# Layer 0: the attention's reciprocal behind the first kept products, and the first down product ahead of the first spread

## The chip, the cores and the metric

The kernel runs on all 8 cores of one Trainium2 chip. Each core has five engines that run side by side: TensorE (PE, matrix products into PSUM), VectorE (DVE), ScalarE (ACT), GpSimd (POOL) and SyncE (SP, which issues the DMAs here). They meet only at semaphores. Every core computes all of layer 0, with which this document deals, and its own share of the tokens in layer 1; the program is the same on each. The metric is the device time in microseconds of the slowest core.

## The reference

Two transformer layers over 2048 tokens of 256 features. The change lies in layer 0, which computes, from the normed input `xn`,

```python
# attention with a linear kernel, 16 heads of 16
qp = elu(q) + 1.0
kp = elu(k) + 1.0
kv = einsum('bhsd,bhse->bhde', kp, v)
z = einsum('bhsd,bhd->bhs', qp, kp.sum(axis=2))[..., None]
attn = einsum('bhsd,bhde->bhse', qp, kv) / (z + EPS)
out = attn @ o_w.T + o_b
# feed-forward, 1024 wide; of each four neighbouring h the two largest magnitudes are kept
h = silu(xn @ w_gate) * (xn @ w_up)
h_sparse = h * (position in top_k(|h| in groups of 4, 2))
x = x + out + h_sparse @ w_down
```

Layer 1 (softmax attention with 16 heads of 128, and a mixture of 16 experts) follows and is left as it is.

## The kernel before

All of layer 0 is written by hand, engine by engine, in the order in which each engine is to run it; there is no scheduler. The 2048 tokens are taken as four chunks of 512 columns (`n` = 0 to 3), the 1024 inner columns of the feed-forward as eight units of 128 (`i` = 0 to 7), and four units make a group, since the four members of a top-2-of-4 choice lie in four units. Each full-precision product is made of three matmuls of high and low parts (`PARTS`): a value x is split into a high part (rounded, written by ScalarE) and a low part (x minus the high part, written by VectorE or GpSimd).

One unit of the feed-forward passes through these steps, all named as in the code:

- `gate_up(n, i)` on TensorE (L396): two halves of six matmuls, the gate into one PSUM bank, the up product into the next. Three pairs of banks go round (`pair`, `bank_free`): each user waits until the user three places earlier has been read. So `gate_up(0, 7)` waits for `member(0, 4)`, `gate_up(1, 0)` for `member(0, 5)`.
- `silu(n, i)` on ScalarE (L631), once the gate half is there. It writes one of two places of `sg` and so waits for the member two units earlier.
- `member(n, i)` on VectorE (L927): silu times up, into `hh`.
- `magnitude(n, i)` on ScalarE (L639): the absolute value.
- `compare(g)` (L932, three instructions), `count(g)` (L943 and L946, eight instructions on bf16 values) and `keep(g)` (L953, four instructions) on VectorE: which two of four are kept, for group g = 2n or 2n + 1.
- `kept_hi` on ScalarE (L647) and `kept_lo` on GpSimd (L836), four instructions each: the parts of the kept products, into `hsh` and `hsl`.
- `down(n, s)` on TensorE (L426): 48 matmuls of a chunk's group s.

The attention of layer 0 runs in between. Its denominators for all four chunks are computed at once. TensorE leaves z in a PSUM bank, ScalarE adds the epsilon and writes it into `zr` (L738, semaphore `z_eps`), VectorE takes its reciprocal in place (L1063, `z_rdy`), ScalarE makes a high part `zrh` and a masked copy `zlow` (L743, L744), and VectorE combines them into `zparts` (L1067, `zr_lo`). Then `spread(n)` on TensorE (L488, two matmuls) spreads a chunk's denominators over the heads' columns, `divide(n)` on VectorE (L958) multiplies the query features by them, `divided_hi` on ScalarE (L652, into `ath`) and `divided_lo` on GpSimd (L840) split the result, and `project(n)` on TensorE (L439, 24 matmuls) multiplies it with the folded output weights `moh`, `mol` into the same banks as `down`. `mol` is written on VectorE (L1070).

`room` is one large SBUF buffer whose columns are named many times over. `zr` and `zlow` lie in columns 8704 to 9728. These belong to `hsl` (8704 to 10752), the low parts of the kept products. That is why GpSimd's `kept_lo(0)` waits for `zr_lo`: it may write there only when the denominators have been used. The staging places of the weights are `stg`, at 0, 1024 and 10752.

## Time and profile before

| | |
|---|---|
| time, median of 3 runs | 565.14 us (565.07 to 565.27) |
| the profiled execution's own time | 565.13 us |
| its span, slowest core (core 3) | 563.0 us (cores 560.6 to 563.0) |
| granted TensorE clock | 0.999 to 1.000 on all cores |
| TensorE busy | 540.9 us, 96% of the span |
| VectorE busy | 343.3 us, 61% |
| ScalarE busy | 291.1 us, 52% |
| GpSimd busy | 175.1 us, 31% |

The span is the time from the first to the last instruction on the slowest core; the time has 2.1 us more. Times in rows are microseconds from the start of the span. All rows here are of core 3. A row of the order of time stands for one or more like instructions in a row; where it ends in a bracket, the engine stood idle for so long before it, and the bracket names what released it. The matmuls are pipelined: a row of TensorE lasts longer than the distance to the next start. An instruction of VectorE starts up to 0.09 us before the one ahead of it has ended.

### The profile page before, as it was taken

What the parts mean: (1) busy time and instruction counts of PE and PEld (TensorE: products, weight loads), DVE (VectorE), ACT (ScalarE), POOL (GpSimd) and SP (SyncE); (2) the same over time, 40 slices, a digit from 0 to 9 for tenths busy, and PEclk for the clock granted to TensorE, in tenths of its full rate; (3) what the DMA queues carried; (4) which work ended last, traced back from release to release, by engine and by line L of the source; (5) the groups of instructions that cost most, each with busy time, mean ns of one, the idle gap of its engine ahead of it and who ended that gap; (6) DMA issues with size and microseconds to landing.
All of it is one profiled execution on the core that took longest, in us unless ns stands there. A gap on an engine that the chain in (4) does not pass through costs nothing.

```text
span 563.0 us, 9443 instructions; the slowest of 8 cores (560.6 to 563.0 us)
## 1 busy us (share of the span) xinstructions
PE 540.9 (96%) x3622; PEld 491.6 (87%) x3622; DVE 343.3 (61%) x717; ACT 291.1 (52%) x552; POOL 175.1 (31%) x100
## 2 busy tenths in 40 slices
PE   3999989999999999899999999999999999999997
PEld 2788767887987989788999999989999999999997
DVE  5977598579579579864555555555444455413573
ACT  2687343375375376844544444444444445684572
POOL 0077903551252271663110000000000000489790
PEclk9999999999999999999999999999999999999999
DMA  8522000000010012004011000000001003268860
GB/s 169 177 80 89 6 0 1 1 6 1 0 44 0 2 43 76 5 14 125 2 37 38 1 2 0 1 2 1 0 3 38 1 1 112 80 177 182 246 188 20
DMA packets 13902, 27.78 MB, mean 49 GB/s; under 512 B 2449, under 2 KB 7074, under 8 KB 13858
## 3 DMA queue, kind: packets, MB, share of 16 engines
q1 hardware_dynamic: 13858, 27.18, 17.2%
q8 instruction: 29, 0.48, 0.3%
q14 instruction: 15, 0.12, 0.1%
HBM read 26.64 MB, written 0.28 MB: 48 GB/s over the span
## 4 chain that ended last, share of the span: by engine, by line
PE 64%; DVE 15%; DMA 6%; ACT 6%; POOL 4%; issue 3%; SPq 1%; DVEq 0%; ACTq 0%; POOLq 0%
PE ps L1394 17%; PE ps L1366 16%; PE ps L396 6%; PE ps L1382 5%; DMA cst<-ctab 3%; PE ps L426 3%; PE ps L359 2%; PE ps L1476 2%; POOL w0l L1696 2%; DMA acc_f<-in_x 2%; DVE room_f L932 2%; PE ps L1486 2%; POOL acc_r L1696 2%; PE ps L510 2%; PE ps L439 2%
## 5 line engine op out<-in xcount | busy, mean ns | idle before, releaser
L1696 POOL TENSOR_TENSOR w0l<-estg,w0h 128x1024 fp32r<-128x1024 f32 (+1 forms) x14 | 29.6, 2135 | 223.8 <-ACT w0h L1583 223.8
L1708 DVE TENSOR_REDUCE mx<-ps 128x1 f32<-128x1024 f32 (+7 forms) x48 | 43.5, 913 | 67.8 <-PE ps L1366 66.6
L1394 PE MATMUL ps<-room_r,w0l 128*128 128x256 f32 x272 | 76.9, 283 | 0.0
L1394 PE MATMUL ps<-acc_r,w0h 128*128 128x256 f32 x272 | 76.9, 283 | 0.0
L1394 PE MATMUL ps<-room_r,w0h 128*128 128x256 f32 x272 | 76.9, 283 | 0.0
L1556 ACT ACTIVATE w0h<-ps 128x512 fp32r<-128x512 f32 x68 | 37.4, 596 | 59.0 <-PE ps L1382 58.9
L1549 ACT ACTIVATE qp_f<-ps,nb 128x1024 f32<-128x1024 f32 (+7 forms) x48 | 41.1, 864 | 49.7 <-DVE nb L1718 44.8
L396 PE MATMUL ps<-xTh,w0h 128*128 128x512 f32 x128 | 51.2, 400 | 2.0 <-DVE room_f L927 2.0
L1394 PEld LDWEIGHTS ps<-acc_r,w0h 128*128 128x128 f32 x272 | 52.1, 191 | 0.5
L1394 PEld LDWEIGHTS ps<-room_r,w0h 128*128 128x128 f32 x272 | 52.1, 191 | 0.5
L1394 PEld LDWEIGHTS ps<-room_r,w0l 128*128 128x128 f32 x272 | 52.1, 191 | 0.0
L1738 DVE TENSOR_TENSOR w0l<-ps,w0h 128x512 fp32r<-128x512 f32 x68 | 43.7, 684 | 11.4 <-ACT w0h L1556 11.3
L1366 PE MATMUL ps<-xTh,room_r 128*128 128x512 f32 (+2 forms) x160 | 50.5, 374 | 0.0
L396 PE MATMUL ps<-xTl,w0h 128*128 128x512 f32 x128 | 49.9, 390 | 0.0
L396 PE MATMUL ps<-xTh,w0l 128*128 128x512 f32 x128 | 49.9, 390 | 0.0
L426 PE MATMUL ps<-w0h,room_r 128*128 128x256 f32 x224 | 41.5, 283 | 0.9 <-POOL room_r L836 0.9
L836 POOL TENSOR_TENSOR room_r<-hh_f,room_r 128x512 fp32r<-128x512 f32 x16 | 22.7, 1450 | 48.3 <-ACT room_r L647 35.1
L1382 PE MATMUL ps<-ident,qp_f 128*128 128x128 f32 x272 | 36.1, 274 | 1.0 <-DVE w0l L1738 1.0
L426 PEld LDWEIGHTS ps<-w0h,room_r 128*128 128x128 f32 x224 | 35.4, 192 | 1.6 <-issue 1.3
L1382 PEld LDWEIGHTS ps<-ident,qp_f 128*128 128x128 f32 x272 | 31.1, 140 | 6.2 <-issue 2.7
L631 ACT ACTIVATE sg_f<-ps 128x512 f32<-128x512 f32 x32 | 18.8, 591 | 30.7 <-PE ps L396 30.7
L1366 PEld LDWEIGHTS ps<-xTh,room_r 128*128 128x128 f32 x160 | 29.1, 188 | 3.9
(282 smaller groups left out, 1513.4 us busy)
## 6 DMA issues: line engine op xcount, KB each, us to landing
qp_f<-in_wexp SPq DMA_DIRECT2D x16, 384.0 KB, 5.9
estg<-in_wexp SPq DMA_DIRECT2D x9, 384.0 KB, 5.2
room_f<-in_w SPq DMA_DIRECT2D x6, 512.0 KB, 3.5
estg<-in_wv SPq DMA_DIRECT2D x4, 512.0 KB, 10.5
estg<-in_wo SPq DMA_DIRECT2D x4, 512.0 KB, 4.5
acc_f<-in_x SPq DMA_DIRECT2D x3, 512.0 KB, 12.3
room_f<-in_w SPq DMA_DIRECT2D x4, 256.0 KB, 6.2
room_f<-in_wk SPq DMA_DIRECT2D x2, 512.0 KB, 5.3
```

What stands on the lines that cost most here:

```text
L396: e = nc.tensor.matmul(ps[:, pair("gate", n, i) + g, :], w[a][:, o:o + P], x[b][:, k, cols(n)], start=c == 0, stop=c == 5)
L426: e = nc.tensor.matmul(ps[:, t // 2, (t % 2) * D:(t % 2 + 1) * D], hs[a][:, j, t * P:(t + 1) * P], w[b][:, o:o + D], start=s == 0 and t % ...
L631: nc.scalar.activation(sg[:, i % 2, :], ps[:, pair("gate", n, i), :], ACT.Silu).then_inc(sg_rdy, 1)
L836: nc.gpsimd.tensor_tensor(hsl[:, k, :], hh[g % 2][:, k, :], hsh[:, k, :].bitcast(F32), ALU.subtract).then_inc(hs_lo, 1)
L1366: e = nc.tensor.matmul(flat(a, a + w), place(qk[x], j, g)[:, k, :], xT[y][:, k, tok:tok + w], start=n == 0, stop=n == 5, skip_group_check= ...
L1382: e = nc.tensor.transpose(ps[:, turned(c), k * P:(k + 1) * P], pr[i % 2][:, t * P:(t + 1) * P], ident[:])
L1394: e = nc.tensor.matmul(ps[:, 6 + u % 2, 0:D], pt[a][:, t, :], xn[b][:, t - at, :], start=t == at and k == 0, stop=t == at + j and k == 2)
L1549: nc.scalar.activation(pr[i % 2][:, a:b], flat(a, b), ACT.Exp, bias=nb[:, i % 2, k:k + 1], scale=SCALE, accum_out=rs[:, i, x:x + 1]).then_ ...
L1556: nc.scalar.activation(pth[:, c * TC:(c + 1) * TC, :], ps[:, turned(c), :].rearrange("p (t x) -> p t x", x=P), ACT.Copy).then_inc(pt_hi, 1)
L1696: nc.gpsimd.tensor_tensor(b, staged(k), a.bitcast(F32), ALU.subtract).then_inc(w_lo, 1)
L1708: nc.vector.tensor_reduce(mx[:, i % 2, x:x + 1], flat(a, b), AX.X, ALU.max).then_inc(mx_rdy, 1)
L1738: nc.vector.tensor_tensor(ptl[:, c * TC:(c + 1) * TC, :], ps[:, turned(c), :].rearrange("p (t x) -> p t x", x=P), pth[:, c * TC:(c + 1) * ...
```

## The change

Nothing is added or removed; instructions change places, one wait goes, and one buffer moves.

- `zr` and `zlow` move from columns 8704 to 9728 of `room` to columns 10752 to 11776, the third staging place of the weights. `kept_lo(0)` no longer waits for `zr_lo`.
- On VectorE the reciprocal stands behind `member(0, 5)` and `mol`, not ahead of `member(0, 4)`; `zparts` stands behind `member(0, 7)`. `member(1, 0)` and `divide(0)` stand between `compare(1)` and `count(1)`, not behind `count(1)`.
- On ScalarE `silu(0, 5)`, `silu(0, 6)` and `kept_hi(0, 0)` stand ahead of the two copies that need the reciprocal, and these stand behind `silu(0, 7)`.
- On TensorE `down(0, 0)` stands ahead of `spread(0)`.

```diff
--- before.py
+++ after.py
@@ -193,12 +193,12 @@
         wqst = room[:, 11776:12288]
 
         moh, mol = [x[:, OFF_Q:OFF_Q + KT * D].rearrange("p (k o) -> p k o", k=KT) for x in (wh, wl)]
-        zr = room[:, 8704:9216]
+        zr = room[:, 10752:11264]
         zrh, zparts = [x[:, OFF_K:OFF_K + CH] for x in (wh, wl)]
         headed = resid[:].rearrange("p a b -> p (a b)")[:, 0:D + 2]
         heads = headed[:, 0:D].rearrange("p (k x) -> p k x", k=KT)
         is_low, sign = headed[:, D:D + 1], headed[:, D + 1:D + 2]
-        zlow = room[:, 9216:9728]
+        zlow = room[:, 11264:11776]
 
         q2l = [wh[:, 1024:2048], wl[:, 1024:2048], roomr[:, 10752:11776], ath[:].rearrange("p k c -> p (k c)")]
         wkr = [ksum[:].rearrange("p t d -> p (t d)"), hh0[:].rearrange("p s c -> p (s c)")[:, 1024:2048], room[:, 0:1024], room[:, 1024:2048]]
@@ -555,8 +555,8 @@
             gate_up(0, 6)
             gate_up(0, 7)
             gate_up(1, 0)
+            down(0, 0)
             spread(0)
-            down(0, 0)
             for n in range(1, NCH):
                 if n >= 2:
                     gate_up(n, 0)
@@ -739,16 +739,16 @@
             act.wait_ge(mo_ps, 1)
             nc.scalar.activation(moh.rearrange("p k o -> p (k o)"), ps[:, 0, :], ACT.Copy).then_inc(mo_hi, 1)
             silu(0, 4)
+            silu(0, 5)
+            silu(0, 6)
+            kept_hi(0, 0)
+            magnitude(0, 4)
+            magnitude(0, 5)
+            silu(0, 7)
             act.wait_ge(z_rdy, 1)
             nc.scalar.activation(zrh, zr, ACT.Copy).then_inc(zr_hi, 1)
             nc.scalar.activation(zlow, zr, ACT.Copy, scale=is_low).then_inc(zr_hi, 1)
-            silu(0, 5)
-            magnitude(0, 4)
-            kept_hi(0, 0)
-            silu(0, 6)
-            magnitude(0, 5)
             magnitude(0, 6)
-            silu(0, 7)
             magnitude(0, 7)
             for n in range(1, NCH):
                 if n >= 2:
@@ -830,7 +830,6 @@
             def kept_lo(g):
                 if g == 0:
                     pool.wait_ge(mo_ps, 1)
-                    pool.wait_ge(zr_lo, 1)
                 for k in range(4):
                     pool.wait_ge(hs_hi, g * 4 + k + 1)
                     nc.gpsimd.tensor_tensor(hsl[:, k, :], hh[g % 2][:, k, :], hsh[:, k, :].bitcast(F32), ALU.subtract).then_inc(hs_lo, 1)
@@ -1059,19 +1058,21 @@
             member(0, 3)
             compare(0)
             count(0)
-            dve.wait_ge(z_eps, 1)
-            nc.vector.reciprocal(zr, zr).then_inc(z_rdy, 1)
             member(0, 4)
             keep(0)
-            dve.wait_ge(zr_hi, 2)
-            nc.vector.scalar_tensor_tensor(zparts, zrh.bitcast(F32), sign, zlow, ALU.mult, ALU.add).then_inc(zr_lo, 1)
             member(0, 5)
             dve.wait_ge(mo_hi, 1)
             nc.vector.tensor_tensor(mol.rearrange("p k o -> p (k o)"), ps[:, 0, :], moh.rearrange("p k o -> p (k o)").bitcast(F32),
                                     ALU.subtract).then_inc(mo_lo, 1)
+            dve.wait_ge(z_eps, 1)
+            nc.vector.reciprocal(zr, zr).then_inc(z_rdy, 1)
             member(0, 6)
             member(0, 7)
+            dve.wait_ge(zr_hi, 2)
+            nc.vector.scalar_tensor_tensor(zparts, zrh.bitcast(F32), sign, zlow, ALU.mult, ALU.add).then_inc(zr_lo, 1)
             compare(1)
+            member(1, 0)
+            divide(0)
             count(1)
             for n in range(1, NCH):
                 g = 2 * n - 1
@@ -1079,10 +1080,8 @@
                     compare(g)
                     turned_lo(n - 2)
                     count(g)
-                member(n, 0)
-                if n == 1:
-                    divide(0)
                 if n >= 2:
+                    member(n, 0)
                     keep(g, [0, 1])
                     query_lo(n - 2)
                     keep(g, [2, 3])
```

VectorE from `count(0)` (L943, L946) on. L927 is a member, L953 keep, L1063 the reciprocal, L1067 `zparts`, L1070 `mol`; before:

```order
L943 TENSOR_TENSOR room_f<-room_f 128x512 x4
L946 TENSOR_TENSOR room_f<-room_f 128x512 x4
L1063 RECIPROCAL room_f<-room_f 128x512
L927 TENSOR_TENSOR room_f<-sg_f,ps 128x512
L953 SCALAR_TENSOR_TENSOR hh_f<-room_f,hh_f 128x512 x4
L1067 SCALAR_TENSOR_TENSOR w0l<-w0h,resid,room_f 128x512
L927 TENSOR_TENSOR room_f<-sg_f,ps 128x512
L1070 TENSOR_TENSOR w0l<-ps,w0h 128x512
L927 TENSOR_TENSOR room_f<-sg_f,ps 128x512 x2
```

The same place in the changed kernel, where lines are one less (L926 a member, L952 keep) and the reciprocal is L1068, `zparts` L1072, `mol` L1065:

```order
L942 TENSOR_TENSOR room_f<-room_f 128x512 x4
L945 TENSOR_TENSOR room_f<-room_f 128x512 x4
L926 TENSOR_TENSOR room_f<-sg_f,ps 128x512
L952 SCALAR_TENSOR_TENSOR hh_f<-room_f,hh_f 128x512 x4
L926 TENSOR_TENSOR room_f<-sg_f,ps 128x512
L1065 TENSOR_TENSOR w0l<-ps,w0h 128x512
L1068 RECIPROCAL room_f<-room_f 128x512
L926 TENSOR_TENSOR room_f<-sg_f,ps 128x512 x2
L1072 SCALAR_TENSOR_TENSOR w0l<-w0h,resid,room_f 128x512
```

The reciprocal has moved behind two members, keep and `mol`, and `zparts` behind two more members.

VectorE from `compare(1)` (L932) on, with `divide(0)` at L958 and `divide(1)` at the end; before:

```order
L932 TENSOR_TENSOR room_f<-room_f 128x512
L943 TENSOR_TENSOR room_f<-room_f 128x512 x4
L946 TENSOR_TENSOR room_f<-room_f 128x512 x4
L927 TENSOR_TENSOR hh_f<-sg_f,ps 128x512
L958 TENSOR_TENSOR qp_f<-qp_f,ps 128x2x512
L953 SCALAR_TENSOR_TENSOR room_f<-room_f 128x512 x4
L927 TENSOR_TENSOR hh_f<-sg_f,ps 128x512
L958 TENSOR_TENSOR qp_f<-qp_f,ps 128x2x512
```

The same place in the changed kernel (L931 compare, L942 and L945 count, L957 divide):

```order
L931 TENSOR_TENSOR room_f<-room_f 128x512
L926 TENSOR_TENSOR hh_f<-sg_f,ps 128x512
L957 TENSOR_TENSOR qp_f<-qp_f,ps 128x2x512
L942 TENSOR_TENSOR room_f<-room_f 128x512 x4
L945 TENSOR_TENSOR room_f<-room_f 128x512 x4
L952 SCALAR_TENSOR_TENSOR room_f<-room_f 128x512 x4
L926 TENSOR_TENSOR hh_f<-sg_f,ps 128x512
L957 TENSOR_TENSOR qp_f<-qp_f,ps 128x2x512
```

The eight instructions of `count(1)` have moved behind `divide(0)`, so that they and the four of `keep(1)` follow each other without anything between.

TensorE at the end of `gate_up(1, 0)` (L396), `spread(0)` (L488) and the start of `down(0, 0)` (L426), with the semaphores waited for; before:

```order
L396 MATMUL ps<-xTh,w0l 128x512
L488 MATMUL ps<-w0l,hdb 128x512 [waits a_h_rdy,a_zr_lo,a_hd_rdy]
L488 MATMUL ps<-w0l,hdb 128x512
L426 MATMUL ps<-w0h,room_r 128x256 [waits a_hs_hi,a_w_lo,a_hs_lo,a_mo_lo,a_z_eps]
L426 MATMUL ps<-w0l,room_r 128x256
```

The same place in the changed kernel:

```order
L396 MATMUL ps<-xTl,w0h 128x512
L396 MATMUL ps<-xTh,w0l 128x512
L426 MATMUL ps<-w0h,room_r 128x256 [waits a_hs_hi,a_w_lo,a_hs_lo,a_mo_lo,a_z_eps]
L426 MATMUL ps<-w0l,room_r 128x256
L426 MATMUL ps<-w0h,room_r 128x256 x2
```

`spread(0)`, and with it the wait for `zparts`, has moved behind the 48 matmuls of `down(0, 0)`.

## Rows read from the trace of the kernel before

**Rows 1.** Waits of TensorE over the whole run: us in total, times, longest
```profile
PE ps L325 <- DVE room_f L892: 7.9, 1, 7.9
PE ps L396 <- DVE room_f L927: 2.0, 2, 1.4
```

**Rows 2.** Order of time, TensorE: start us, us, engine, line, operation, count [idle before]
```profile
73.06 0.39 PE L396 MATMUL ps<-xTh,w0h 128*128 128x512 f32 x1
...
75.78 0.39 PE L396 MATMUL ps<-xTh,w0h 128*128 128x512 f32 x1
...
80.11 0.47 PE L396 MATMUL ps<-xTh,w0h 128*128 128x512 f32 x1 [1.45 <-DVE room_f L927]
...
83.67 0.50 PE L396 MATMUL ps<-xTh,w0h 128*128 128x512 f32 x1 [0.58 <-DVE room_f L927]
...
88.30 0.35 PE L426 MATMUL ps<-w0h,room_r 128*128 128x256 f32 x1 [0.94 <-POOL room_r L836]
...
94.12 0.40 PE L396 MATMUL ps<-xTh,w0h 128*128 128x512 f32 x1
...
97.62 0.50 PE L396 MATMUL ps<-xTh,w0h 128*128 128x512 f32 x1
...
100.88 0.35 PE L439 MATMUL ps<-w0h,ath 128*128 128x256 f32 x1 [0.23 <-POOL qp_r L840]
...
106.56 0.28 PE L426 MATMUL ps<-w0h,room_r 128*128 128x256 f32 x1
```

**Rows 3.** Order of time, VectorE, 76 to 98 us
```profile
76.07 3.34 DVE L1063 RECIPROCAL room_f<-room_f 128x512 f32<-128x512 f32 x1
...
87.67 3.84 DVE L932 TENSOR_TENSOR room_f<-room_f 128x1536 bf16<-128x1536 f32 x3 [0.76 <-ACT room_f L639]
91.54 1.43 DVE L943 TENSOR_TENSOR room_f<-room_f 128x512 bf16<-128x512 bf16 x4
...
94.23 0.68 DVE L927 TENSOR_TENSOR hh_f<-sg_f,ps 128x512 f32<-128x512 f32 x1
94.83 1.22 DVE L958 TENSOR_TENSOR qp_f<-qp_f,ps 128x1024 f32<-128x1024 f32 x1
95.96 2.49 DVE L953 SCALAR_TENSOR_TENSOR room_f<-room_f 128x512 f32<-128x512 bf16 x4
```

**Rows 4.** Order of time, GpSimd, 83 to 101 us
```profile
83.16 5.00 POOL L836 TENSOR_TENSOR room_r<-hh_f,room_r 128x512 fp32r<-128x512 f32 x4 [13.16 <-DVE w0l L1067]
97.28 3.46 POOL L840 TENSOR_TENSOR qp_r<-qp_f,ath 128x1024 fp32r<-128x1024 f32 x1 [9.12 <-ACT ath L652]
```

**Rows 5.** Order of time, ScalarE, 71 to 98 us
```profile
71.90 0.60 ACT L631 ACTIVATE sg_f<-ps 128x512 f32<-128x512 f32 x1 [0.79 <-PE ps L396]
79.45 0.63 ACT L743 ACTIVATE w0h<-room_f 128x512 fp32r<-128x512 f32 x1 [6.95 <-DVE room_f L1063]
...
81.59 2.18 ACT L647 ACTIVATE room_r<-hh_f 128x512 fp32r<-128x512 f32 x4
...
96.14 1.06 ACT L652 ACTIVATE ath<-qp_f 128x1024 fp32r<-128x1024 f32 x1 [8.02 <-DVE qp_f L958]
```

**Rows 6.** Order of time, VectorE and GpSimd, 115 to 120 us
```profile
115.71 1.29 DVE L953 SCALAR_TENSOR_TENSOR hh_f<-room_f,hh_f 128x512 f32<-128x512 bf16 x2
...
115.99 2.16 POOL L836 TENSOR_TENSOR room_r<-hh_f,room_r 128x512 fp32r<-128x512 f32 x1 [10.27 <-ACT room_r L647]
...
118.11 2.54 POOL L836 TENSOR_TENSOR room_r<-hh_f,room_r 128x512 fp32r<-128x512 f32 x2
...
118.64 1.40 DVE L877 BATCH_NORM_STATS2 bst<-acc_f 128x6 f32<-128x256 f32 x4
```

**Rows 7.** Order of time, VectorE and GpSimd, 51 to 57 us
```profile
51.77 2.17 DVE L1034 TENSOR_TENSOR ksum_f<-ksum_f,room_f 128x1024 f32<-128x1024 f32 x1
...
53.01 3.20 POOL L814 TENSOR_TENSOR w0l<-room_f,w0h 128x1024 fp32r<-128x1024 f32 x1
...
53.98 2.77 DVE L1037 TENSOR_TENSOR ksum_f<-ksum_f 128x512 f32<-128x512 f32 x1
```

## The prediction

> **What bounds the kernel now.** I read the waits of TensorE over the run first, then its order of time between 73 and 107 us, then VectorE, GpSimd and ScalarE in that stretch, and at last two places where VectorE and GpSimd meet. TensorE is busy 96% of the span, and its waits are few and short [rows 1]: what a change can give is what TensorE waits. In the changed stretch it waits four times [rows 2]: 1.45 us ahead of gate_up(0, 7), 0.58 us ahead of gate_up(1, 0), 0.94 us ahead of down(0, 0) and 0.23 us ahead of project(0). The chain behind these waits is one of VectorE and GpSimd. The reciprocal of 3.34 us stands ahead of member(0, 4) [rows 3], and gate_up(0, 7) needs the PSUM pair that this member frees. GpSimd's kept_lo(0) starts only at 83.16, when zparts is written, and its last of four ends at 88.16 [rows 4]; down(0, 0) starts at 88.30.
>
> How much the stops cost is read from whole blocks. Two unhindered gate blocks start at 73.06 and 75.78 [rows 2], 2.72 us a block. The next would start at 78.50 and starts at 80.11. From 78.50 to the start of project(0) at 100.88 are 22.38 us. The work in it: four gate blocks, 4 x 2.72 = 10.88; down(0, 0), 94.12 - 88.30 = 5.82; two spreads, each (97.62 - 94.12) - 2.72 = 0.78 [rows 2]. Sum 18.26, so 4.1 us are stops and their refilling of the pipeline.
>
> **The reciprocal behind member(0, 4), keep(0), member(0, 5).** VectorE's count(0) ends so that the next instruction starts at 76.07 [rows 3]. That is now member(0, 4): start to start 0.60 (94.23 to 94.83), done by 76.75. gate_up(0, 7) wants it at 78.50, so the stop of 1.61 us (80.11 - 78.50) goes. keep(0) starts at 76.67; its four take 2.49 us [rows 3], the last starting at 78.48 and ending at 79.16. member(0, 5) is done by 79.8; gate_up(1, 0) wants it at 78.50 + 2.72 = 81.22, so the 0.58 us stop goes too, with 1.4 us to spare. ScalarE must not be late for it: gate_up(0, 4) is the block ahead of 73.06, so it began near 70.3, and its silu starts at 71.90 [rows 5], some 1.57 us later. So silu(0, 5) starts near 74.65 and silu(0, 6) near 77.35.
>
> **kept_lo(0) without its wait on the reciprocal.** ScalarE's kept_hi(0, 0) follows silu(0, 6) at 77.87, its first copy is done at 78.44 and its four at 80.0 (2.18 us for four [rows 5]). GpSimd may then start at 78.5, not 83.16. It meets keep(0) there. The rows show what this costs: at 115.99 a subtraction of GpSimd starts while the third keep runs, and takes 2.16 us instead of 1.27 (two in 2.54 at 118.11) [rows 6]; it ends 1.15 us behind the end of the fourth keep (115.71 + 1.29 = 117.00). So I take the end of keep(0), 79.16, plus 1.16 = 80.32, and three more at (5.00 - 1.28) / 3 = 1.24 [rows 4]: the low parts are ready at 84.05. TensorE follows 0.14 us later (88.16 to 88.30), at 84.20. It could start at 78.50 + 5.44 = 83.94. So down(0, 0) starts at 84.2, with 0.26 us of stop left. mol (0.68 us behind member(0, 5), about 80.4) is in time. The reciprocal runs at 80.3 to 83.6 beside these subtractions. The trace has no long one beside GpSimd. Ends: it costs nothing (four single-input statistics at 118.64 [rows 6] lie beside the two subtractions of 1.27 us), or it holds GpSimd its whole 3.34 us. I take nothing, as the statistics are the nearer row in kind, and keep the other end as a rival.
>
> **spread(0) behind down(0, 0).** down ends at 84.20 + 5.82 = 90.02, spread(0) at 90.80, seen by VectorE near 90.90. All that spread and divide need is there: the reciprocal ends at 83.6, zrh and zlow follow in 1.2 us (79.45 to 80.69 in the rows of before [rows 5]), zparts is written by 85.7, the two last magnitudes by 85.95, compare(1) then takes at most its 3.84 us [rows 3] and member(1, 0) is done by about 90.4. So divide(0) starts at 90.90 and, start to start 1.13 (94.83 to 95.96), count(1) at 92.03. This term is near zero for TensorE itself: the same two matmuls, elsewhere.
>
> **count(1) behind divide(0).** Here something is given back. Before, count(1) (91.54 to 94.23, 2.69 us) was over when divide(0) ran, and only keep(1) met GpSimd's divided_lo(0) [rows 3]. Even so that subtraction took 3.46 us at 97.28 [rows 4], and ended 2.28 us behind the end of keep(1) (95.96 + 2.49 = 98.45, 97.28 + 3.46 = 100.74). Now eight count instructions and four of keep stand right behind divide(0), each starting before the one ahead has ended. ScalarE copies ath 0.09 us behind divide (92.11), 1.06 us [rows 5], so GpSimd asks at 93.35, in the middle of count(1). Ends of its cost: none of count's bf16 instructions holds it, or all do. The nearest row is keep, whose instructions (two SBUF inputs as well, one of them bf16) hold GpSimd across the boundary of two of them. So I take all: count(1) 92.03 + 2.69 = 94.72, keep(1) to 94.72 + 2.49 = 97.21, divided_lo(0) to 97.21 + 2.28 = 99.49, project(0) at + 0.14 (100.74 to 100.88) = 99.64. TensorE would be ready at 90.80 + 2.72 + 0.78 + 2.72 = 97.02: a stop of 2.6 us.
>
> Where VectorE leaves a gap, GpSimd gets in: L1037 had to wait for the end of L1034, started 0.04 us behind it (53.98, after 51.77 + 2.17 = 53.94), and was held until GpSimd's waiting 3.20 us had ended at 56.21 [rows 7]. The chain from count(1) to keep(1) has no such gap in the rows. "SBUF — State Buffer" of the Trainium skill, section "SBUF: two separate sides", says that VectorE with two SBUF inputs and GpSimd take a shared port pair in turn, whichever starts first having it for its whole instruction. By that rule taken instruction by instruction, GpSimd would get in after one count instruction; the 115.99 row speaks for the whole chain instead. What the rule gives is the first rival below.
>
> **The sum.** 4.1 us of stops go, 0.26 us at down(0, 0) and 2.6 us at project(0) come: project(0) starts at 99.65 instead of 100.88, 1.2 us earlier. Behind it all is as before: divided_lo(0) ends at 99.49, kept_lo(1) takes 5.0 us more, to 104.5, and down(0, 1) would start at 99.65 + 5.68 (100.88 to 106.56 [rows 2]) = 105.33. VectorE has member(1, 1) at 97.8 and divide(1) at 99.0, in time for 102.6 and later. No later transfer or wait has a fixed time; they follow TensorE. The move of zr to other columns of room costs nothing: the same shapes, in a staging slot that no later weight of layer 0 fills. Profiled execution: 565.13 - 1.2 = 563.9 us, its span 563.0 - 1.2 = 561.8. The median of the runs shown is 565.14, the same.
>
> **Rivals.**
> GpSimd gets in between two count instructions. For it: it gets in at a gap of 0.04 us [rows 7]. Against: [rows 6] and the 3.46 us at 97.28 [rows 4]. It would run 93.8 to 96.1, and VectorE would stand that long; keep(1) ends at 99.6, member(1, 1) at about 101.4, and kept_lo(1), alternating with keep(1), at 104.45. down(0, 1) starts at 104.6 instead of 106.56: 1.95 us, 563.2.
> The bf16 count does not hold GpSimd, keep does. For it: no row has count beside GpSimd, and the half-width types make it the fastest VectorE work here (1.43 us for four). Against: it too has two SBUF inputs. divided_lo(0) ends by 95.7, keep(1) at about 98.1, kept_lo(1) at 103.05, down(0, 1) starts at 103.2: 3.4 us, 561.8.
> Slower: the reciprocal holds GpSimd. kept_lo(0)'s second subtraction asks at 80.3, as the reciprocal starts, and ends at 83.6 + 1.16 = 84.75, the fourth at 87.25; down(0, 0) starts at 87.4, 3.2 us later than above, divide(0) at 94.1, count and keep last until 100.4, project(0) starts at 102.85, later than the 100.88 of before by 2.0 us: 567.1. It decides from about 1.2 us of hold on, since that eats the gain. Against it: the statistics of [rows 6].
> The gain is lost later: a stop that grows by what is won, 565.1. The slack of down(0, 1) above is 0.7 us, so little speaks for it.
>
> **How the numbers follow.** Forecast as above 0.60, GpSimd between counts 0.10, count without hold 0.16, the slower rival 0.05, lost later 0.09. The predicted time is 563.9. Its own range is 563.5 to 564.4 (a tenth or two in each of three links). With the bf16 rival and the one between counts taken in, 561.6 to 564.7; left out are the two last rivals and the tails. A measurement of this kernel tells about 0.2% (1.1 us) from no change. The forecast of 1.2 us lies just beyond it, so its 0.60 goes 0.37 to faster and 0.23 to the same; with the rivals faster is 0.63, the same 0.30, slower 0.07.
>
> **What would show it.** No wait of TensorE ahead of gate_up(0, 7) and gate_up(1, 0); down(0, 0) starting near 84.2 behind a wait under 0.5 us on GpSimd; GpSimd's first kept_lo(0) about 1.8 us long; divided_lo(0) some 6 us long, from 93.4 to 99.5, beside count(1) and keep(1); a wait of project(0) of about 2.5 us, now the longest in the stretch. A divided_lo(0) of 2.4 us, or count instructions stretched or delayed, would make a rival right; a reciprocal with a stretched subtraction beside it, the slower one.

## The result, and the profile after

The changed kernel takes 563.22 us (median of 5 runs, 562.03 to 564.05), the kernel before 565.07 us in the same comparison (median of 5, 564.47 to 565.27). The ratio is 0.9961, with a 95% interval of 0.9948 to 0.9973: faster by 0.4%, 1.5 to 2.9 us. The forecast was 563.9 us, 1.2 us less than before; the rival in which GpSimd gets in between two count instructions gave 563.2. Some executions, whatever the kernel, run in a slower state, in which the cores of a die are granted a lower clock and take some per cent longer; all times and ratios below are of executions in the fast state.

The top of the page of the changed kernel, its span and busy times (us, share of the span, instructions):

```profile
span 561.1 us, 9443 instructions; the slowest of 8 cores (557.9 to 561.1 us)
## 1 busy us (share of the span) xinstructions
PE 540.4 (96%) x3622; PEld 491.5 (88%) x3622; DVE 345.6 (62%) x717; ACT 291.4 (52%) x552; POOL 175.6 (31%) x100
```

Busy times are those of before within 0.5 us, but for VectorE's, 2.3 us more for the same 717 instructions: some of its instructions stand held by GpSimd (the rows below show them), and a held instruction counts as busy.

The four longest waits of TensorE over the run (us in total, times, longest), to be set beside [rows 1]:

```profile
PE ps L325 <- DVE room_f L891: 7.5, 1, 7.5
PE ps L338 <- DVE xTl L896: 2.6, 3, 1.4
...
PE ps L510 <- DVE xTl L977: 1.1, 2, 0.8
...
PE ps L396 <- DVE hh_f L926: 0.9, 1, 0.9
```

The 2.0 us of waits of L396 for `member` on VectorE in two places have become 0.9 us in one, and the waits of L426 and L439 for GpSimd [rows 2] are not there any more. The waits of L338 belong to the input stage, in which nothing changed. That of L510 was 1.5 us in three places before and is 1.1 in two: the stop of 0.35 us ahead of `second_queries(0)` has gone too.

TensorE in order of time (core 1, the slowest of this execution; columns as in [rows 2]):

```profile
70.12 0.39 PE L478 MATMUL ps<-w0h,room_r 128*128 128x256 f32 x1
...
79.12 0.39 PE L396 MATMUL ps<-xTh,w0h 128*128 128x512 f32 x1
...
81.84 0.39 PE L396 MATMUL ps<-xTh,w0h 128*128 128x512 f32 x1
...
84.83 0.36 PE L426 MATMUL ps<-w0h,room_r 128*128 128x256 f32 x1
...
94.36 0.73 PE L488 MATMUL ps<-w0l,hdb 32*128 32x512 f32 x2
...
97.87 0.28 PE L439 MATMUL ps<-w0h,ath 128*128 128x256 f32 x1
...
101.78 0.50 PE L396 MATMUL ps<-xTh,w0h 128*128 128x512 f32 x1 [0.88 <-DVE hh_f L926]
...
104.92 0.36 PE L426 MATMUL ps<-w0h,room_r 128*128 128x256 f32 x1
```

And the row of the kernel before that serves as origin for its core 3:

```profile
69.49 0.39 PE L478 MATMUL ps<-w0h,room_r 128*128 128x256 f32 x1
```

L478 is `outer_weights`, the last work of TensorE ahead of the change. `gate_up(0, 7)` starts at 79.12 and `gate_up(1, 0)` at 81.84, 2.72 us apart and without a stop; `down(0, 0)` at 84.83; L488 at 94.36 is `spread(1)`; `project(0)` starts at 97.87 with no bracket; `gate_up(1, 3)` at 101.78 has waited 0.88 us for `member(1, 1)`; `down(0, 1)` starts at 104.92.

The table gives these places as distances from the start of `outer_weights` in us, the median of the eight cores of the profiled execution of each kernel; all eight agree within 0.1 us up to `down(0, 1)`.

| | down(0, 0) | project(0) | down(0, 1) | end of the span |
|---|---|---|---|---|
| before | 18.82 | 31.39 | 37.08 | 492.9 (491.9 to 493.6) |
| forecast | 14.71 | 30.16 | 35.84 | |
| changed | 14.73 | 27.77 | 34.82 | 489.7 (489.0 to 491.0) |

At `project(0)` 3.6 us are gained, at `down(0, 1)` 2.26 us are left. With the 0.35 us at `second_queries(0)` 2.5 us are left at `down(2, 0)`, the first down product of the third chunk (92.54 against 95.07, on all cores within 0.1 us). By the end of the span the cores of one execution lie up to 2 us apart, so the rest of the 3.2 us there cannot be named.

VectorE and GpSimd in the same stretch (core 1):

```profile
80.90 3.33 DVE L1068 RECIPROCAL room_f<-room_f 128x512 f32<-128x512 f32 x1
...
86.59 3.49 DVE L931 TENSOR_TENSOR room_f<-room_f 128x1536 bf16<-128x1536 f32 x3 [0.29 <-ACT room_f L639]
...
91.52 1.22 DVE L957 TENSOR_TENSOR qp_f<-qp_f,ps 128x1024 f32<-128x1024 f32 x1 [0.84 <-PE ps L488]
92.66 1.42 DVE L942 TENSOR_TENSOR room_f<-room_f 128x512 bf16<-128x512 bf16 x4
94.00 3.62 DVE L945 TENSOR_TENSOR room_f<-room_f 128x512 bf16<-128x512 bf16 x4
97.54 3.59 DVE L952 SCALAR_TENSOR_TENSOR room_f<-room_f 128x512 f32<-128x512 bf16 x4
101.05 0.67 DVE L926 TENSOR_TENSOR hh_f<-sg_f,ps 128x512 f32<-128x512 f32 x1
```

```profile
79.22 5.46 POOL L835 TENSOR_TENSOR room_r<-hh_f,room_r 128x512 fp32r<-128x512 f32 x4 [8.61 <-ACT room_r L647]
93.97 2.69 POOL L839 TENSOR_TENSOR qp_r<-qp_f,ath 128x1024 fp32r<-128x1024 f32 x1 [9.28 <-ACT ath L652]
99.02 5.75 POOL L835 TENSOR_TENSOR room_r<-room_f,room_r 128x512 fp32r<-128x512 f32 x4 [2.36 <-ACT room_r L647]
```

L1068 at 80.90 is the reciprocal, L931 `compare(1)`, L957 `divide(0)`, L942 and L945 `count(1)`, L952 `keep(1)`, L926 `member(1, 1)`. On GpSimd L835 is `kept_lo`, L839 `divided_lo(0)`. The last three of `kept_lo(0)` ran beside the reciprocal, and the four took 5.46 us, the forecast 5.55: the reciprocal holds nobody. `divided_lo(0)` asks at 93.97, in the middle of count, and takes 2.69 us, not the 6 us of the forecast. The four of L945 take 3.62 us instead of 1.43, and those of `keep(1)` 3.59 instead of 2.49 [rows 3]: it is VectorE that is held, once in count (one instruction of 2.61 us, by `divided_lo(0)`) and once in keep (by `kept_lo(1)`, which starts at 99.02). So `member(1, 1)` comes at 101.05, and `gate_up(1, 3)` waits for it.

### The profile page after: what moved, and what is told of

The parts are those of the page before. It is cut to its first block, busy times and chain, and to the rows that moved or that the text cites. A ratio compares the mean times of both kernels' runs of the same rounds, so it can differ in the third digit from the quotient of the medians.

```text
span 561.1 us, 9443 instructions; the slowest of 8 cores (557.9 to 561.1 us)
## 1 busy us (share of the span) xinstructions
PE 540.4 (96%) x3622; PEld 491.5 (88%) x3622; DVE 345.6 (62%) x717; ACT 291.4 (52%) x552; POOL 175.6 (31%) x100
## 4 chain that ended last, share of the span: by engine, by line
PE 79%; DVE 10%; DMA 4%; ACT 4%; issue 1%; SPq 1%; DVEq 0%; ACTq 0%
PE ps L1393 17%; PE ps L1365 16%; PE ps L396 12%; PE ps L1381 5%; PE ps L426 5%; PE ps L1475 5%; PE ps L1485 3%; PE ps L359 2%; DMA acc_f<-in_x 2%; PE ps L1439 2%; PE ps L1453 2%; PE ps L510 2%; DMA cst<-ctab 1%; DVE bst L876 1%; PE ps L1401 1%
## 5 line engine op out<-in xcount | busy, mean ns | idle before, releaser
L396 PE MATMUL ps<-xTh,w0h 128*128 128x512 f32 x128 | 51.1, 399 | 0.9 <-DVE hh_f L926 0.9
L396 PE MATMUL ps<-xTl,w0h 128*128 128x512 f32 x128 | 49.9, 390 | 0.0
L396 PE MATMUL ps<-xTh,w0l 128*128 128x512 f32 x128 | 49.9, 390 | 0.0
L426 PE MATMUL ps<-w0h,room_r 128*128 128x256 f32 x224 | 41.6, 284 | 0.2
L835 POOL TENSOR_TENSOR room_r<-hh_f,room_r 128x512 fp32r<-128x512 f32 x16 | 23.2, 1478 | 42.7 <-ACT room_r L647 42.7
L426 PEld LDWEIGHTS ps<-w0h,room_r 128*128 128x128 f32 x224 | 35.4, 192 | 1.2 <-issue 1.0
```

The costliest lines, as they stand in the source:

```text
L396: e = nc.tensor.matmul(ps[:, pair("gate", n, i) + g, :], w[a][:, o:o + P], x[b][:, k, cols(n)], start=c == 0, stop=c == 5)
L426: e = nc.tensor.matmul(ps[:, t // 2, (t % 2) * D:(t % 2 + 1) * D], hs[a][:, j, t * P:(t + 1) * P], w[b][:, o:o + D], start=s == 0 and t % ...
L835: nc.gpsimd.tensor_tensor(hsl[:, k, :], hh[g % 2][:, k, :], hsh[:, k, :].bitcast(F32), ALU.subtract).then_inc(hs_lo, 1)
```

## The experiments

Each was compared with the kernel before on the same chip. Distances are those of the table above.

### The count back behind compare

```diff
             compare(1)
+            count(1)
             member(1, 0)
             divide(0)
-            count(1)
```

> The changed kernel with count(1) put back directly behind compare(1), ahead of member(1, 0) and divide(0); all else as changed. Places are told as distance from the start of outer_weights (L478) on TensorE; down(0, 1) starts 37.1 us behind it in the kernel before and 34.8 us in the changed one. Here GpSimd asks for divided_lo(0) near the start of the third instruction of keep(1), and count(1) meets nothing. Turns (GpSimd gets the pair at the next boundary between two VectorE instructions): divided_lo(0) takes about 3.0 us, the fourth keep is held over 2 us, project(0) waits about 1.0 us, down(0, 1) starts at 34.4. Chain (VectorE keeps the pair until its last back-to-back instruction is done): divided_lo(0) takes about 3.5 us as in the kernel before, no VectorE instruction is held, project(0) waits about 1.6 us, down(0, 1) at 35.0. Either way the time is within 0.5 us of the changed kernel, some 2 us below before; so moving count(1) is not what brought the gain.

Measured: 562.94 us, ratio 0.9962 (0.9947 to 0.9977), the same as the changed kernel within the interval. Rows of core 2 for GpSimd's `divided_lo(0)`, `keep(1)` on VectorE and `project(0)` on TensorE:

```profile
95.07 3.43 POOL L839 TENSOR_TENSOR qp_r<-qp_f,ath 128x1024 fp32r<-128x1024 f32 x1 [11.17 <-ACT ath L652]
...
93.76 2.49 DVE L952 SCALAR_TENSOR_TENSOR room_f<-room_f 128x512 f32<-128x512 bf16 x4
...
98.64 0.35 PE L439 MATMUL ps<-w0h,ath 128*128 128x256 f32 x1 [1.41 <-POOL qp_r L839]
```

`divided_lo(0)` takes 3.43 us, no keep is held (2.49 us for four), `project(0)` waits 1.41 us, and `down(0, 1)` starts at 35.01. That is the chain theory's picture in each number (3.5, none, 1.6, 35.0), and not the turns that the changed kernel had just shown. The place of `count(1)` is worth 0.2 us at `down(0, 1)` and, since the stop ahead of `second_queries(0)` is back here, 0.5 us at `down(2, 0)` (93.02 against 92.54); the times cannot tell it.

### spread(0) back ahead of down(0, 0)

```diff
+            spread(0)
             down(0, 0)
-            spread(0)
```

> The changed kernel with spread(0) put back ahead of down(0, 0) on TensorE; all else as changed. spread(0) must wait for zparts, which is written about 16.2 us behind the start of outer_weights: TensorE, ready at 14.5, waits about 1.6 us there, and down(0, 0) starts near 17.1 instead of 14.7. divide(0) then comes about 0.8 us earlier, so the stops of gate_up(1, 3) and down(0, 1) behind it go. Both theories: down(0, 1) starts at 34.9 to 35.2, within 0.4 us of the changed kernel. If the order of down and spread alone mattered, it would be 1.6 us later than in the changed kernel (36.4).

Measured: 563.25 us, ratio 0.9972 (0.9961 to 0.9983). `spread(0)` waits 1.68 us for `zparts`, and `down(0, 0)` starts at 16.91, on all eight cores. `down(0, 1)` starts near 34.9 on five of them, 0.1 us later than in the changed kernel, as expected: there the stop only lies elsewhere. On the other three it starts at 36.25. These three lost 1.5 us in `down(0, 0)` (7.35 us instead of 5.86), while their granted clock was down behind the stop. Rows of core 2 (`spread(0)`, then the stretch from 88 to 90, busy times and PEclk), and the same stretch of core 1, which stood as long and kept its clock:

```profile
85.15 0.70 PE L488 MATMUL ps<-w0l,hdb 32*128 32x512 f32 x2 [1.68 <-DVE w0l L1072]
...
88.00:90.00 2.00, 2.00 (x12) 2.00 (x11) 2.00 (x4) 0.00 (x0) 0.00 (x0) 0.50 0.00 0
```

```profile
88.00:90.00 2.00, 2.00 (x19) 2.00 (x19) 2.00 (x4) 0.00 (x0) 0.00 (x0) 1.00 0.00 0
```

0.50 is the lower of the two levels, 1.2 GHz. So the order of these two does bring something: it takes away a stop that costs 1.4 us more on some cores, and the time is that of the slowest core. The ratios (0.9972 here, 0.9961 with the order changed) lie that way, but their intervals overlap.

Not expected either was what GpSimd does (core 2, then count and keep on VectorE):

```profile
91.80 6.13 POOL L839 TENSOR_TENSOR qp_r<-qp_f,ath 128x1024 fp32r<-128x1024 f32 x1 [8.35 <-ACT ath L652]
...
90.48 1.42 DVE L942 TENSOR_TENSOR room_f<-room_f 128x512 bf16<-128x512 bf16 x4
91.82 1.43 DVE L945 TENSOR_TENSOR room_f<-room_f 128x512 bf16<-128x512 bf16 x4
93.16 2.49 DVE L952 SCALAR_TENSOR_TENSOR room_f<-room_f 128x512 f32<-128x512 bf16 x4
```

GpSimd asks 0.31 us behind the start of the fourth count instruction, exactly as in the changed kernel, and is held 6.13 us, until `keep(1)` is over at 95.65. Count and keep take their usual 1.42, 1.43 and 2.49 us. This is what was forecast for the changed kernel. It costs under 0.1 us here, since TensorE has lost the time at `spread(0)` already: from the start of `gate_up(1, 2)` to `project(0)` are 2.94 us on core 1, and 2.86 in the changed kernel.

### The buffer moved, nothing else

```diff
-        zr = room[:, 8704:9216]
+        zr = room[:, 10752:11264]
-        zlow = room[:, 9216:9728]
+        zlow = room[:, 11264:11776]
...
                     pool.wait_ge(mo_ps, 1)
-                    pool.wait_ge(zr_lo, 1)
```

This is on the kernel before; its order stays.

> The kernel before with only zr and zlow moved to the staging place and the wait of kept_lo(0) for zr_lo taken away; no instruction changes its place. GpSimd then asks for kept_lo(0) about 0.9 us earlier, while the fourth keep(0) runs and zparts follows. Turns: it gets in behind that keep, zparts is held by about 1.2 us, down(0, 0) starts about 0.9 us earlier. Chain: it gets in behind zparts, down(0, 0) starts at most 0.3 us earlier. In both the gain at down(0, 0) is lost ahead of project(0), since its chain (count(1), member(1, 0), divide(0), divided_lo(0)) does not move: the time is that of before within 0.3 us.

Measured: 564.32 us against 564.90, ratio 0.9990 (0.9981 to 0.9999). GpSimd's `kept_lo(0)` and `divided_lo(0)`, `down(0, 0)` and `project(0)` on TensorE (core 2):

```profile
82.53 5.53 POOL L835 TENSOR_TENSOR room_r<-hh_f,room_r 128x512 fp32r<-128x512 f32 x4 [12.38 <-ACT room_r L647]
97.18 3.46 POOL L839 TENSOR_TENSOR qp_r<-qp_f,ath 128x1024 fp32r<-128x1024 f32 x1 [9.12 <-ACT ath L652]
...
88.20 0.35 PE L426 MATMUL ps<-w0h,room_r 128*128 128x256 f32 x1 [0.69 <-POOL room_r L835]
...
100.78 0.36 PE L439 MATMUL ps<-w0h,ath 128*128 128x256 f32 x1 [0.24 <-POOL qp_r L839]
```

GpSimd asks at 82.53, gets in behind `zparts`, and `down(0, 0)` starts at 18.55, 0.27 us earlier, as the chain theory has it; `project(0)` (31.13) and `down(0, 1)` (36.82) keep 0.26 us of it. I had expected it to be lost by then.

### The order changed, the buffer not moved

```diff
-        zr = room[:, 10752:11264]
+        zr = room[:, 8704:9216]
-        zlow = room[:, 11264:11776]
+        zlow = room[:, 9216:9728]
...
                     pool.wait_ge(mo_ps, 1)
+                    pool.wait_ge(zr_lo, 1)
```

> The changed kernel with zr and zlow back in the columns of hsl, and so with the wait of kept_lo(0) for zr_lo again; the new order on every engine stays. kept_lo(0) then starts when zparts is written, 16.2 us behind outer_weights, and takes 5 us: down(0, 0) starts near 21.4 (14.7 in the changed kernel, 18.8 before), and spread(0), divide(0) and project(0) all follow it. down(0, 1) near 40 to 41 (37.1 before): slower than the kernel before by 2 to 4 us, 567.5 to 569. If the new order alone brought the gain, it would be as fast as the changed kernel.

Measured: 574.25 us, ratio 1.0166 (1.0143 to 1.0188): slower by 9.4 us by the ratio, much more than expected. `down(0, 0)` and `spread(0)` on TensorE, `kept_lo(0)` on GpSimd, `compare(1)` on VectorE, and three stretches of TensorE (busy times, then the granted clock as PEclk), core 3:

```profile
95.02 0.55 PE L426 MATMUL ps<-w0h,room_r 128*128 128x256 f32 x1 [9.71 <-POOL room_r L836]
...
102.70 0.73 PE L488 MATMUL ps<-w0l,hdb 32*128 32x512 f32 x2
...
87.02 7.86 POOL L836 TENSOR_TENSOR room_r<-hh_f,room_r 128x512 fp32r<-128x512 f32 x4 [15.82 <-DVE w0l L1073]
...
87.17 6.59 DVE L932 TENSOR_TENSOR room_f<-room_f 128x1536 bf16<-128x1536 f32 x3 [0.29 <-ACT room_f L639]
...
84.00:95.00 11.00, 1.31 (x6) 0.76 (x5) 9.29 (x7) 2.77 (x5) 7.86 (x4) 0.72 0.00 0
95.00:103.00 8.00, 7.98 (x49) 7.86 (x50) 0.69 (x1) 0.00 (x0) 0.00 (x0) 0.75 0.00 0
103.00:113.00 10.00, 9.87 (x52) 7.65 (x50) 9.53 (x13) 3.32 (x5) 4.72 (x3) 1.00 0.01 2
```

Two things were missed. `kept_lo(0)` now meets `compare(1)`, and each of their instructions but GpSimd's first waits for one of the other engine: GpSimd takes 7.86 us for four instead of 5.0, VectorE 6.59 us for three instead of 3.5. And TensorE stands for 9.71 us, in which its granted clock falls: its mean is 0.72 in the stretch of the stop and 0.75 in the 8 us behind it, and 1.00 from then on, so part of that time runs at the lower of its two levels, 1.2 GHz. `down(0, 0)`, from its start to `spread(0)`, takes 7.7 us instead of 5.9. So the new order needs the moved buffer, and the two together make the gain.

### Two more edits on top

```diff
                 gate_up(n, 3)
+                if n == 1:
+                    gate_up(n, 4)
                 down(n - 1, 1)
-                for i in range(4, NI0):
+                for i in range(5 if n == 1 else 4, NI0):
...
-                    keep(g)
-                member(n, 1)
-                divide(n)
+                    member(n, 1)
+                    keep(g)
+                    divide(n)
```

The lower part is the branch of chunk 1 on VectorE: `member(1, 1)` ahead of `keep(1)`.

> The changed kernel with two more edits for chunk 1: member(1, 1) ahead of keep(1) on VectorE, and gate_up(1, 4) ahead of down(0, 1) on TensorE. In the changed kernel gate_up(1, 3) waits 0.87 us for member(1, 1), which stands behind the held count and keep, and down(0, 1) starts about 0.3 us late behind kept_lo(1). Turns: both stops go, kept_lo(1) ends about 0.6 us later but down(0, 1) is wanted 2.7 us later; the second block of TensorE behind project(0) ends 1.2 to 1.5 us earlier than in the changed kernel, time 561.8. Chain (as it was forecast, with GpSimd held until keep(1) is over): project(0) would be the late one and the time would be that of the changed kernel plus 0.6 us.

Measured: 561.81 us (561.11 to 562.71), ratio 0.9950 (0.9935 to 0.9964), the changed kernel's being 0.9961 (0.9948 to 0.9973). It is faster than the kernel before by 2.8 us by the ratio; against the changed one the ratios say 0.6 us, and their intervals overlap. So the time does not show a gain over the changed kernel, though the 561.8 that was expected is met by the median. The four longest waits of TensorE over the run (core 5):

```profile
PE ps L325 <- DVE room_f L893: 9.8, 1, 9.8
PE ps L510 <- DVE xTl L979: 2.2, 3, 1.0
PE ps L522 <- DVE room_r L984: 1.2, 1, 1.2
PE ps L1385 <- DVE w0l L1741: 0.9, 2, 0.6
```

No wait of `gate_up` for a member is left in the layer. On TensorE the gain is plain at first: `down(1, 0)` starts at 50.05, in the changed kernel at 51.55, before at 53.74, on all eight cores. The waits of L510 have grown to 2.2 us in three places (1.1 in two in the changed kernel): TensorE now comes sooner to `second_queries` than the parts that it multiplies, so 1.0 of the 1.5 us is given back there: `down(2, 0)` starts at 92.08, in the changed kernel at 92.54, 0.5 us apart.

### Why GpSimd gets in, or not

The same request, at the same point of the same instructions, ended in 2.7 us or in 6.1 us, and on all eight cores alike. Seven kernels were to tell what decides. All but the split count were run once, for the trace; their times are not used. The first three change what VectorE does ahead of `divide(0)`: a filler on VectorE in the changed kernel, and an added wait in the one with `spread(0)` first.

```diff
             member(1, 0)
+            nc.vector.reciprocal(bkv[:, 0:88], bkv[:, 0:88])
             divide(0)
```

> The changed kernel with one more VectorE instruction between member(1, 0) and divide(0): a reciprocal of 88 columns of a buffer that nothing reads any more, about 0.6 us. VectorE stands idle 0.84 us there in the changed kernel, waiting for spread(0); the filler leaves some 0.2 us of that, and nothing else moves. The question is why the same request of GpSimd, 0.31 us behind the start of the fourth count instruction, got in behind the fifth in the changed kernel (divided_lo(0) 2.69 us, a count instruction held 2.6 us) and only behind the last keep with spread(0) first (6.13 us, none held). Idle theory (it depends on whether VectorE stood idle ahead of divide(0) at all): as in the changed kernel, 2.7 us. Amount theory (it depends on how far VectorE's instructions have piled up): may go either way, and then the pile is less than 0.8 us deep. Surroundings theory (TensorE and ScalarE beside it decide, not VectorE): 2.7 us.

Measured: `divided_lo(0)` 2.70 us, a count instruction held 2.62 us.

```diff
             member(1, 0)
+            nc.vector.reciprocal(bkv[:, 0:180], bkv[:, 0:180])
             divide(0)
```

> As the kernel with 88 columns, but with 180, about 1.2 us: VectorE goes straight from member(1, 0) through the filler into divide(0), which starts about 0.4 us later. Idle theory: GpSimd is now held until keep(1) is over, divided_lo(0) takes about 6.1 us, no count instruction is held, and project(0) waits about 3 us. Surroundings theory: 2.7 us as in the changed kernel, since TensorE and ScalarE stand where they stood within 0.4 us.

Measured (GpSimd, core 1):

```profile
93.02 2.70 POOL L839 TENSOR_TENSOR qp_r<-qp_f,ath 128x1024 fp32r<-128x1024 f32 x1 [9.48 <-ACT ath L652]
```

VectorE went from `member(1, 0)` through the filler (1.27 us) to `divide(0)` without a gap, and GpSimd got in all the same. The idle theory falls.

```diff
             member(1, 0)
+            dve.wait_ge(y_ps, 1)
             divide(0)
```

> The kernel with spread(0) ahead of down(0, 0), in which divided_lo(0) took 6.13 us, with a wait of VectorE ahead of divide(0) for the end of down(0, 0): VectorE stands idle some 2.5 us there. Idle theory: GpSimd gets in between two count instructions, divided_lo(0) takes 2.7 us and one count instruction is held about 2.6 us. Surroundings theory: TensorE has its gate blocks there as in the changed kernel, so 2.7 us as well; this run tells only whether idling is enough, the one with 180 columns whether it is needed.

Measured: 2.70 us instead of 6.13, a count instruction held 2.62 us. So in this kernel, the one in which GpSimd was held, the added wait turns it round. It makes `divide(0)` later, leaves VectorE idle ahead of it and puts other work of TensorE beside it, all at once.

The next one was meant to use the 0.84 us in which VectorE stands idle ahead of `divide(0)`.

```diff
             compare(1)
+            count(1, first=True)
             member(1, 0)
             divide(0)
-            count(1)
+            count(1, first=False)
```

`first` chooses the first four instructions of count or the last four.

> The changed kernel with the first four instructions of count(1) ahead of member(1, 0) and divide(0), in the time that VectorE stands idle; the other four stay behind divide(0). divide(0) starts about 0.5 us later, keep(1) ends about 0.9 us earlier if nothing is held. GpSimd asks during the first keep. Idle theory: no idle time ahead of divide(0), so it is held until keep(1) is over and divided_lo(0) takes about 4.7 us; project(0) waits about 1.5 us; down(0, 1) starts 35.0 us behind outer_weights (34.8 in the changed kernel). Turns always: divided_lo(0) takes about 3 us, project(0) does not wait, a keep is held; down(0, 1) at about 34.4. The time is within 0.5 us of the changed kernel in both.

Measured: 562.99 us, ratio 0.9966 (0.9952 to 0.9981), `down(0, 1)` at 35.00. GpSimd (core 2):

```profile
95.33 4.78 POOL L839 TENSOR_TENSOR qp_r<-qp_f,ath 128x1024 fp32r<-128x1024 f32 x1 [9.81 <-ACT ath L652]
```

GpSimd is held past all four keeps, and the price is that of the chain. That is the number which the idle theory gave, though the filler of 180 columns had ruled that theory out. Here GpSimd asks at the last count instruction, with keeps to follow.

Two runs change what ScalarE does behind `ath`: idle in the changed kernel, busy in the one with `spread(0)` first.

```diff
+                if n == 1:
+                    act.wait_ge(at_lo, 1)
                 silu(n, 1)
```

> The changed kernel with silu(1, 1) on ScalarE waiting until divided_lo(0) is done, so that ScalarE stands idle behind ath. So far GpSimd got in at the boundary of the fifth and sixth count instructions in four kernels (changed, fillers of 88 and 180 columns, idling added), and there silu(1, 1) ran on ScalarE at that moment, whether VectorE had stood idle or not; it was held to the end of keep(1), 6.13 us, in the one kernel where silu(1, 1) was not running (spread(0) first). ScalarE theory: what ScalarE does beside the boundary decides; divided_lo(0) takes 6.1 us here, no count is held and project(0) waits about 2.6 us, as was forecast for the change. TensorE theory (down(0, 0) running beside, or the gate blocks, decides): 2.7 us as in the changed kernel.

```diff
                     divided_hi(0)
+                    nc.scalar.activation(bkv[:], bkv[:], ACT.Copy)
```

> The kernel with spread(0) ahead of down(0, 0), with one more ScalarE instruction directly behind ath: a copy of a 128x512 buffer onto itself, about 0.6 us, as long as the silu that runs there in the changed kernel; nothing reads the buffer any more. ScalarE theory: GpSimd gets in, divided_lo(0) takes 2.7 us instead of 6.13 and a count instruction is held 2.6 us. TensorE theory: 6.1 us as without the copy, since down(0, 0) still runs beside it.

Measured, each `divided_lo(0)` (the first in the changed kernel, the second in the other):

```profile
93.75 2.70 POOL L841 TENSOR_TENSOR qp_r<-qp_f,ath 128x1024 fp32r<-128x1024 f32 x1 [9.28 <-ACT ath L652]
```

```profile
92.55 6.12 POOL L840 TENSOR_TENSOR qp_r<-qp_f,ath 128x1024 fp32r<-128x1024 f32 x1 [8.35 <-ACT ath L652]
```

ScalarE idle and GpSimd in; ScalarE busy and GpSimd held. The ScalarE theory falls in both directions.

The last is the changed kernel with a longer filler.

```diff
             member(1, 0)
+            nc.vector.reciprocal(bkv[:, 0:340], bkv[:, 0:340])
             divide(0)
```

> As the kernels with a filler of 88 and 180 columns, but with 340, about 2.3 us. ScalarE beside it does not decide (GpSimd got in with ScalarE idle, and did not with a copy added). With 180 columns VectorE did not stand idle, but the matmuls that divide(0) waits for were done only some 0.2 us before it started; here they are done about 1.4 us before, as they were 4 us before in the kernel with spread(0) first. Fresh-wait theory (GpSimd gets in between back-to-back instructions only if VectorE's queue was held at a wait shortly before): divided_lo(0) takes about 6.1 us and no count instruction is held. TensorE theory (the gate blocks beside it, where the kernel with spread(0) first has down(0, 0)): 2.7 us again, a count instruction held 2.6 us.

```profile
93.84 2.70 POOL L839 TENSOR_TENSOR qp_r<-qp_f,ath 128x1024 fp32r<-128x1024 f32 x1 [10.48 <-ACT ath L652]
```

Measured: 2.70 us again, with the matmuls of `spread(0)` done 1.3 us before `divide(0)` starts. The fresh-wait theory falls too.

What is left is the TensorE theory: gate blocks and `spread(1)` ran beside the boundaries inside count in the kernels where GpSimd got in, and `down(0, 0)` in the two where it did not. The cores of the kernel with `spread(0)` first rule it out as well. On its core 1, whose clock did not fall, `gate_up(1, 1)` had begun 0.16 us ahead of the request of GpSimd:

```profile
91.56 0.40 PE L396 MATMUL ps<-xTh,w0h 128*128 128x512 f32 x1
...
91.72 6.13 POOL L839 TENSOR_TENSOR qp_r<-qp_f,ath 128x1024 fp32r<-128x1024 f32 x1 [8.35 <-ACT ath L652]
```

So it was on five cores, while on the other three `down(0, 0)` still ran, and GpSimd was held 6.12 to 6.14 us on all eight. In the kernel with the copy added three cores had the gate block beside, five `down(0, 0)`, and all were held as long.

The cause stays open. One thing goes with the outcome inside count and was not varied by itself: how long GpSimd had stood idle, 8.35 us in the two kernels where it was held and 9.28 us or more where it got in. Among the keeps it does not sort them: with the split count GpSimd was held after 9.81 us idle, and in the changed kernel `kept_lo(1)`, after 2.36 us idle, got in ahead of the last keep, beside `project(0)`.

## Why the prediction was right or wrong

**Reading the stops, right.** The 4.1 us of stops between 78.5 and 100.9 were what there was to gain. Behind that stretch the changed kernel has two new stops, 0.88 us at `gate_up(1, 3)` and some 0.4 us at `down(0, 1)`, and one less, of 0.35 us at L510. In the kernel with the two more edits `down(1, 0)` starts 3.7 us earlier than before.

**The reciprocal behind the members, right.** Both stops of the gate blocks went; ScalarE's `silu` was in time.

**kept_lo(0) without its wait, right to 0.02 us.** `down(0, 0)` at 14.73 against 14.71. The first subtraction met keep and was held until its end: the four took 5.46 us, the forecast 5.55. The reciprocal beside them costs nothing, and the slower rival with it falls.

**spread(0) behind down(0, 0), right for most cores.** The forecast put this term near zero. With `spread(0)` first, five cores lose 0.1 us at `down(0, 1)`; the other three lose 1.4 us, to the clock that falls behind the stop of 1.68 us, which the forecast did not consider.

**count(1) behind divide(0), wrong.** The step that failed is the term of 2.6 us for `project(0)`: "So I take all". It carried the hold seen across one boundary of two keeps [rows 6] over the eight boundaries that lay behind the request. GpSimd got in after one more count instruction, `project(0)` was not late at all (27.77 against 30.16), and the price came out on VectorE instead: 1.4 us later at `down(0, 1)` than a path without stops, by way of `member(1, 1)` and `kept_lo(1)`. The rival that had GpSimd between counts named this mechanism, with 1.95 us gained at `down(0, 1)`; measured 2.26. Its price was a little too high, since it let keep and GpSimd alternate for longer than they did. "SBUF — State Buffer" of the Trainium skill, section "SBUF: two separate sides", says that whichever of the two engines starts first has the shared port pair for its whole instruction. Read instruction by instruction, as the prediction read it for this rival, it agrees with the trace of the changed kernel (2.69 us). In the kernel with `spread(0)` first the same request waited 6.13 us, past eight instructions that started after it; one instruction at a time is not what happened there.

**The total.** 1.2 us was forecast and 1.85 (by medians) to 2.2 (by the ratio) measured, inside the range (561.6 to 564.7) but outside the forecast's own range of 563.5 to 564.4. That the wide range holds it is owed to the rivals that were taken into it, not to the forecast's mechanism. The failed term makes 1.0 us of the difference at `down(0, 1)`, which is all of it that the places on TensorE can show.

**Parts.** The wait removed and the buffer moved bring 0.27 us at `down(0, 0)`; the order without them costs 9.4 us; the places of count and of spread bring 0.2 and 0.1 us at `down(0, 1)`, the latter 1.4 us on the cores whose clock would fall. By subtraction, the rest is the reciprocal behind the members together with the buffer that frees GpSimd from it; no run has these two without the others.

## What to carry to other kernels

When a long instruction is moved off a chain, look at which buffer it shares with the work that is to pass it: here the order and the buffer pay only together. Where VectorE and GpSimd both work on two SBUF inputs, price the meeting by two cases, GpSimd late by the whole chain or VectorE late by one GpSimd instruction, and follow both to TensorE; a hold seen at one boundary says little about a long chain. The work that a held engine makes late is cheapest to cure by handing TensorE another block first and by moving the member that it waits for ahead of the chain: that brought 1.5 us at `down(1, 0)`, of which 0.5 us was left at `down(2, 0)`.

## What the runs showed of the hardware that was not expected

- A two-input subtraction of GpSimd that asks during a chain of two-input VectorE instructions was let in after one more instruction (2.70 us in total, 2.6 us taken from VectorE) or only behind the last (6.13 us), with the same VectorE instructions and the same distance of 0.31 us, and alike on all eight cores. What decides was not found; idle time of VectorE, the age of its last wait, ScalarE's work and the block of TensorE beside it are excluded by runs.
- Where three `compare` instructions and four of `kept_lo` started together, they took turns at every boundary: 6.59 us instead of 3.5 and 7.86 instead of 5.0.
- A reciprocal of 3.33 us on VectorE, with one SBUF input, left three GpSimd subtractions beside it at their 1.28 us.
- A stop of TensorE of 9.71 us brought the mean granted clock to 0.72 in that stretch and 0.75 in the 8 us behind it, and cost 1.8 us in `down(0, 0)` on top of the stop.
- A stop of 1.68 us, the same on all eight cores, was followed on three of them by a fall of the granted clock (0.50 over 2 us on core 2), which cost 1.4 us, and on five by none (1.00).
